# Giving SyncE's 52 single-row steps to GpSimd's gathers in a graph kernel

**Profiler page.** One profiled execution on the slowest core, in us unless ns is written; L12 is line 12 of the kernel. 1 busy time (PEld: TensorE's weight loads), 2 busy tenths in 40 slices (PEclk: granted clock), 3 DMA queues, 4 the chain that ended last, 5 costly groups with the idle time before them and its releaser, 6 DMA issues.

```text
span 5397.6 us, 77586 instructions
## 1 busy us (share of the span) xinstructions
PE 3628.0 (67%) x15263; PEld 1746.4 (32%) x15531; DVE 3002.2 (56%) x6735; ACT 1429.0 (26%) x4018; POOL 2905.5 (54%) x3075
## 2 busy tenths in 40 slices
PE   1344553578777777774547778777777777777754
PEld 1233332233333333332413333333333333333323
DVE  1555664566556556554445555555555555555544
ACT  1433443222222222222442222222222222222210
POOL 6455555655555555554655555555554555455546
PEclk6665555799989889887769989998988999898877
DMA  4344322322222222222422222322322223222236
GB/s 131 91 120 115 96 90 95 96 83 91 79 82 79 84 90 79 89 78 90 123 80 87 87 84 89 91 91 85 96 86 85 85 91 90 86 86 86 91 102 172
DMA packets 295496, 503.28 MB, mean 93 GB/s; under 512 B 70564, under 2 KB 212644, under 8 KB 270180
## 3 DMA queue, kind: packets, MB, share of 16 engines
q1 hardware_dynamic: 184068, 294.22, 15.9%
q0 software_dynamic: 97888, 200.72, 14.7%
q10 hardware_dynamic: 13056, 3.37, 0.3%
HBM read 260.17 MB, written 237.86 MB: 92 GB/s over the span
## 4 chain that ended last, share of the span: by engine, by line
SPq 40%; issue 30%; ACTq 12%; PE 5%; another core or an unknown queue 4%; DVE 3%; ACT 3%; DMA 1%; DVEq 1%; POOL 1%; POOLq 0%
SPq L561 33%; ACTq L741 10%; SPq L559 5%; ACTq L756 2%; ACT pT L782 1%; ACT pM L782 1%; SPq L542 1%; DVEq L993 1%; DVEq L879 1%; PE pM L1231 1%; PE pM L1289 1%; PE pM L1290 1%; PE pM L1291 1%; PE pR L1291 0%
## 5 line engine op out<-in xcount | busy, mean ns | idle before, releaser
L646 POOL DMA_INDIRECT G<-h_tab,SRC x1410 | 1333.5, 946 | 1162.6 <-ACT pT L782 509.2
L646 POOL DMA_INDIRECT G<-feat_tab,SRC x1365 | 1297.4, 950 | 1123.5 <-issue 401.2
L1077 DVE TENSOR_SCALAR CP<-pH,kcode 128x1024 bf16<-128x1024 bf16 x1225 | 912.9, 745 | 155.4 <-remote 62.5
L782 ACT ACTIVATE pM<-G,EW 128x128 f32<-128x128 f32 x1440 | 530.8, 371 | 1454.9 <-issue 1349.0
L782 ACT ACTIVATE pT<-G,EW 128x128 f32<-128x128 f32 x1335 | 489.8, 370 | 1476.0 <-issue 1267.8
L1289 PE MATMUL pC<-CP,A 128*128 128x512 bf16 x1246 | 505.7, 406 | 253.7 <-DVE CP L1077 133.7
L999 DVE SCALAR_TENSOR_TENSOR S<-S,M,pT 128x128 f32<-128x128 f32 x782 | 271.4, 347 | 675.5 <-DMA scan<-S 294.3
L996 DVE SCALAR_TENSOR_TENSOR S<-S,C,pT 128x128 f32<-128x128 f32 x782 | 272.1, 348 | 671.7 <-DMA scan<-S 305.7
L1289 PE MATMUL pM<-CP,A 128*128 128x512 bf16 x1150 | 465.8, 405 | 227.0 <-DVE CP L1077 137.1
L1077 DVE TENSOR_SCALAR U<-pR,kcode 128x1024 bf16<-128x1024 bf16 x735 | 547.7, 745 | 51.5 <-PE pM L1291 21.2
L1290 PE MATMUL pC<-CP,A 128*128 128x512 bf16 x1248 | 504.3, 404 | 22.5 <-issue 15.9
(11 more groups left out here) (204 smaller groups left out, 4217.2 us busy)
## 6 DMA issues: line engine op xcount, KB each, us to landing
scan<-S SPq DMA_DIRECT2D x97, 1032.0 KB
scan<-S SPq DMA_DIRECT2D x97, 1024.0 KB
GP<-h_tab SPq DMA_DIRECT2D x3456, 0.5 KB
GA<-h_tab ACTq DMA_DIRECT2D x3328, 0.5 KB
GA<-feat_tab ACTq DMA_DIRECT2D x3200, 0.5 KB
GP<-feat_tab SPq DMA_DIRECT2D x3200, 0.5 KB
G<-h_tab,SRC POOLq DMA_INDIRECT x1410
G<-feat_tab,SRC POOLq DMA_INDIRECT x1365
```

Source lines behind the costliest of these rows:

```text
L646: pool.indirect_dma_start(out=dst, out_offset=None, in_=table, in_offset=bass.IndirectOffsetOnAxis(ap=idx, axis=0)).then_inc(s, 16)
L782: act.activation(scaled(t), v, ACT.Copy, scale=EW[:, t:t + 1]).then_inc(s_mul, 1)
L1077: dve.tensor_scalar(HOT[phase][:, k % NHOT, :], sources(phase).bitcast(BF16), kcode[:, j:j + 1], None, ALU.is_equal).then_inc(s_o2, 1)
```

**Old kernel.**

| what | value |
|---|---|
| time, median of 3 runs | 5379.02 us (5375.77 to 5390.95) |
| the profiled execution's own time | 5399.44 us |
| its span | 5397.6 us |
| PE busy | 3628.0 us (67%) |
| DVE busy | 3002.2 us (56%) |
| POOL busy | 2905.5 us (54%) |
| ACT busy | 1429.0 us (26%) |
| chain that ended last | SPq 40%, issue 30%, ACTq 12%, PE 5% |

**Reference program.**

```python
h = jnp.maximum(_layernorm(x, axis=-1), 0.0)          # x: 12500 x 128
feat = relu(h @ W_pool + b_pool)
w = edge_weight / jnp.maximum(segment_sum(edge_weight, dst), EPS)[dst]   # 200000 edges, sorted by dst
neigh = segment_max(feat[src] * w[:, None], dst)       # phase 0
rst = h @ W1_self + neigh @ W1_neigh + b1
h = relu(rst / jnp.maximum(norm(rst), EPS))
neigh2 = segment_sum(h[src] * w[:, None], dst) / jnp.maximum(deg, 1.0)[:, None]   # phase 1
out = x + relu(h @ W2_self + neigh2 @ W2_neigh + b2)
```

**Patch.** SyncE fetches no rows. Its 25 + 27 steps are gathered by GpSimd like most of the others, in the same ring of 16 slots. The tile GP and its semaphores go; the index table holds only ScalarE's rows. SyncE's block stores and other transfers stay as they are, as do ScalarE's single rows.

```diff
-NGP = 2
-RLP = 32
-PACE = [[28 if phase == 0 and 7 <= b < 37 else 36 for b in range(NB)] for phase in range(2)]
-DUE = [[sum(pace[:b]) for b in range(NB + 1)] for pace in PACE]
...
-ROWS_SP = [(phase, sync_step(phase, m)) for phase in range(2) for m in range(NRP[phase])]
-PAIR = {pt: m for m, pt in enumerate(ROWS_SP)}
 ORDER = [{t: n for n, t in enumerate(steps)} for steps in STEPS]
...
-FETCHED = set(ROWA) | set(ROWS_SP)
+FETCHED = set(ROWA)
 GORD = [(0, t) for t in SEQ if (0, t) not in PAT and (0, t) not in FETCHED] + \
     [(1, t) for t in range(TS) if (1, t) not in PAT and (1, t) not in FETCHED]
...
-        GP = sb("GP", [P, NGP, D])
...
-                if phase == 0:
-                    sp.wait_ge(s_ix, 1)
                 for b in range(NB):
...
-                    fetch_rows(phase, b)
                     m = len(r) if b < NB - 1 else LAST
                     sp.wait_ge(s_cmb, phase * TS + r[0] + m)
...
-            def fetch_rows(phase, b):
-
-                for q in range(DUE[phase][b], min(DUE[phase][b + 1], P * NRP[phase])):
-                    k, p = phase * NRP[0] + q // P, q % P
-                    if p == 0 and k >= NGP:
-                        ph, before = ROWS_SP[k - NGP]
-                        sp.wait_ge(s_mul, ph * TS + before + 1)
-                    if p % RLP == 0:
-                        ahead[:] = [sp.alloc_register(f"prow{k}_{p + r}") for r in range(RLP)]
-                        sp.load(ahead, IX[len(ROWA) + k:len(ROWA) + k + 1, p:p + RLP])
-                    at = sp.snap(ahead[p % RLP], donate=True)
-                    sp.dma_start(GP[p:p + 1, k % NGP, :].bitcast(U8),
-                                 flat[phase][bass.ds(at, 4 * D)].rearrange("(a d) -> a d", a=1))\
-                        .then_inc(s_prow[k % NGP], 16)
...
-                elif (phase, t) in PAIR:
-                    k = PAIR[phase, t]
-                    act.wait_ge(s_prow[k % NGP], 16 * P * (k // NGP + 1))
-                    v = GP[:, k % NGP, :]
```

More of the change, by code:

```diff
@@ L90 @@
 AAT = {pt: m for m, pt in enumerate(ROWA)}
-NGP = 2
-RLP = 32
-PACE = [[28 if phase == 0 and 7 <= b < 37 else 36 for b in range(NB)] for phase in range(2)]
-DUE = [[sum(pace[:b]) for b in range(NB + 1)] for pace in PACE]
[L97 to L103, removed]
-ROWS_SP = [(phase, sync_step(phase, m)) for phase in range(2) for m in range(NRP[phase])]
-PAIR = {pt: m for m, pt in enumerate(ROWS_SP)}
 ORDER = [{t: n for n, t in enumerate(steps)} for steps in STEPS]
-assert all(t < TS and pt not in PAT for pt in ROWA + ROWS_SP for t in pt[1:])
-FETCHED = set(ROWA) | set(ROWS_SP)
+assert all(t < TS and pt not in PAT for pt in ROWA for t in pt[1:])
+FETCHED = set(ROWA)
 GORD = [(0, t) for t in SEQ if (0, t) not in PAT and (0, t) not in FETCHED] + \
@@ L345, in build @@
         s_arow = [sem(f"s_arow{i}") for i in range(NGS)]
-        s_prow = [sem(f"s_prow{i}") for i in range(NGP)]
         s_ixl = sem("s_ixl")
@@ L546, in store_blocks @@
                 sp.dma_start(tab[:, r[LAST]:TS, :], SR[phase][:, (NB - 1) % NS, LAST:len(r), 0:w]).then_inc(s_tail, 16)
-            ahead = []
-            def fetch_rows(phase, b):
-                for q in range(DUE[phase][b], min(DUE[phase][b + 1], P * NRP[phase])):
-                    k, p = phase * NRP[0] + q // P, q % P
-                    if p == 0 and k >= NGP:
-                        ph, before = ROWS_SP[k - NGP]
-                        sp.wait_ge(s_mul, ph * TS + before + 1)
-                    if p % RLP == 0:
-                        ahead[:] = [sp.alloc_register(f"prow{k}_{p + r}") for r in range(RLP)]
-                        sp.load(ahead, IX[len(ROWA) + k:len(ROWA) + k + 1, p:p + RLP])
-                    at = sp.snap(ahead[p % RLP], donate=True)
-                    sp.dma_start(GP[p:p + 1, k % NGP, :].bitcast(U8),
-                                 flat[phase][bass.ds(at, 4 * D)].rearrange("(a d) -> a d", a=1))\
-                        .then_inc(s_prow[k % NGP], 16)
             def load_nodes(g):
@@ L1447 @@
     srcq = np.stack([srcs[:, list(quad_steps(u))].T.reshape(-1) for u in range(QN)])
-    srcr = filled(np.stack([srcs[:, t] for _, t in ROWA + ROWS_SP]), 0, P, 0)
+    srcr = filled(np.stack([srcs[:, t] for _, t in ROWA]), 0, P, 0)
     given = [filled(x, 0, NP, 0), srcs[:, order], srcq, srcr, dstx, filled(edge_weight, 0, EP, 0),
```

**Outcome.** Change in run time: -6.6%.

The changed kernel takes 5032.33 us (median of 8 runs, 5009.21 to 5038.19), beside 5381.15 us for the kernel before in the same comparison: a ratio of 0.9343, 95% interval 0.9326 to 0.9361. That is 349 us less. The forecast was 740 us less.

The account below looks back on a forecast made before the run. With SyncE's rows gone, GpSimd and TensorE were to bound the edge phases, at about 2030 and 2110 us. That is 340 + 400 = 740 us less, giving 4640 us, range 4380 to 5050 us.

Parts of the forecast that it names:

- SyncE's queue was the pace-setter: Both edge phases: SyncE issues about 36 single rows ahead of each block store; VectorE waits 600 us, ScalarE 315 us.
- The price of 52 gathers, 65 us: GpSimd, edge phases: one gather costs 0.95 us and 0.30 us of gap, so 52 are 65 us.
- That GpSimd's waits would take them in: GpSimd waits 1365 us for ScalarE to free slots, so it can take the 52 gathers.
- The floor of GpSimd: Time GpSimd needs for its gathers: 1738 us in phase 0 and 1796 us in phase 1.
- ScalarE's issue gaps as the same queueing: ScalarE's "issue" gaps are probably the queueing behind SyncE's rows, though no row proves it; no size given.
- The pace after the change: Edge phases: GpSimd and TensorE near their limits, floors not reached; about 2030 and 2110 us, 740 us less.
- The floor of TensorE: Phase 1: TensorE is busy 463.68 of 600 us, 77%, which makes a floor of about 1940 us.
- a rival: Edge phases: ScalarE's single rows pace the steps, waits move there, GpSimd's 65 us add: about 5440 us; chance of slower 0.07.

**Why the gain came, and why it was half of what was forecast.**

**SyncE's queue was the pace-setter: right.** The forecast said that block stores stood behind single rows in a full SyncE queue. When SyncE again issued all 6656 rows into a tile that nobody read, while GpSimd gathered the 52 steps, the kernel took 5394.12 us beside 5393.81 us before: the whole gain of 349 us was lost. With half of these rows it took 5021.7 us beside 5348.08 us, 0.939 of the time before, 0.5 points (hundredths of the time before) above the changed kernel's 0.934. So the main cause of the gain is that the issue time of the rows ahead of each store is gone. With up to 36 rows to a block the queue has no slack and VectorE waits 600 us for stores. With half as many SyncE waits 1065 us for blocks, and VectorE's wait is gone.

**The price of 52 gathers, 65 us: right. That GpSimd's waits would take them in: wrong.** With the 52 steps fetched by nobody (they multiply zeros) the ratio was 0.9227 instead of 0.9343, which is 62 us, give or take 24 us. 51 further gathers cost 76 us. So gathers show at their full price, though GpSimd waited 1365 us for slots before the change and 981 us after it. The floor of GpSimd that the forecast used did hold them in full.

**ScalarE's issue gaps as the same queueing: wrong.** The forecast guessed that ScalarE's idle time with no visible reason came from the full queue of SyncE. It did not: before the multiplications it was 1457.1 + 1413.6 = 2871 us before and 1342.7 + 1533.4 = 2876 us after, with SyncE's rows gone. It was mostly the issuing of ScalarE's own rows: with these left out it was 834 us.

**The pace after the change: the term that was mis-sized.** This is the step that failed. The forecast took 2030 and 2110 us for the two phases, 740 us less than before, from floors of GpSimd (1738 us in phase 0) and TensorE (1940 us in phase 1). So it took for granted that GpSimd would be 86% and TensorE 92% in use. The phases took 2204 and 2302 us, 370 us less: GpSimd reached 79% (1738 of 2204 us) and TensorE 81% (1859.55 us busy of 2302). The floor of TensorE was itself some 40 to 70 us too high, as it was scaled up from one busy stretch: over the whole of phase 1 TensorE's records add up to 1868.97 us in the kernel before, and the 155 matmul records missing there (7681 beside 7836 weight loads) add some 35 us at most.

The sum also held no term for ScalarE's own queue. Its 6528 row issues, its register moves and its 408 loads of addresses fill 1712, 533 and 549 us, 2794 us in all, by the summed durations of their records in the trace of the changed kernel. That is 62% of the 4506 us of the edge phases, in bursts, and row issues lie in front of 2935 of the 3126 multiplications. These are the changed kernel's records of the line that issues the rows (ns min/median/max, first and last start):

```profile
L704 ACTq MOVE GA<-h_tab x3328: 2/29/773, 2562.9 to 4769.1; - x196
L704 ACTq DMA_DIRECT2D GA<-h_tab x3328: 2/213/1409, 2562.9 to 4769.2; - x196
```

and of its timeline:

```profile
3300.11 0.37 ACT L741 ACTIVATE pT<-G,EW 128x128 f32<-128x128 f32 x1 [0.27 <-issue]
3300.18 2.66 ACTq L704 DMA_DIRECT2D GA<-h_tab  x3
3302.89 0.37 ACT L741 ACTIVATE pT<-G,EW 128x128 f32<-128x128 f32 x1 [2.41 <-issue]
...
3320.86 0.52 ACTq L704 DMA_DIRECT2D GA<-h_tab  x2
3321.43 0.34 ACT L741 ACTIVATE pM<-pT,EW 128x128 f32<-128x128 f32 x1 [0.30 <-issue]
3321.50 0.82 ACTq L704 DMA_DIRECT2D GA<-h_tab  x3
```

Three rows take 0.82 us at one place and 2.66 us at another, and the next multiplication has to wait for them, since they stand ahead of it in the same queue.

**But ScalarE's queue does not explain the shortfall by itself.** That would be the easy story, as the chain of the changed kernel gives it 30%. The run with ScalarE's rows taken out and nothing in their place refutes it: it reached 0.9448 of the time before, slower than the changed kernel's 0.9343. ScalarE then waited 2143 us for VectorE instead of 259 us, TensorE's share of the chain rose from 18% to 53%, and the mean granted clock was 0.826 instead of 0.842. The lower clock made TensorE busy some 72 us longer for the same matmuls, beside a kernel at a clock of 0.843 (the one with half the unread rows). Whether this is what made the kernel 57 us slower was not tested.

Why the clock was lower stays open too. On the page "TensorE: Matmul & The Clock Gate", section "HAM oscillation — how this bites in real kernels", the Trainium skill says that waits of TensorE between its matmuls can throttle its clock again and again. The traces don't show more such waits here: from 400 us on TensorE is idle for 1081 us, 521 us of it in 112 stretches of over 2 us, beside 1129 us, 662 us of it in 147 such stretches, in the changed kernel. The clock fell about as often (163 and 164 times), but it was at 1.2 GHz for 1766 us instead of 1586 us.

With a third of the matmuls gone by which TensorE picks rows out of SBUF the gain was 76 us, and ScalarE's queue rose to 45% of the chain. When this was done and ScalarE's rows were gathered by GpSimd too, the ratio was 0.9424. With the 1.4 points for 51 gathers taken off that is 0.928, no better than the 0.920 of the shorter picks alone. VectorE then had 39% of the chain, and a release that the profile ties to nothing on this core had 24%.

So after the change no part is at its limit, and the record names several that hold up the steps: ScalarE's queue, TensorE's picks, GpSimd's gathers, VectorE, and stalls in issue that no wait explains. The chain's shares suggest that they bind by turns, but the run with two of them eased shows that two do not make up the limit. GpSimd's gathers are the one part whose price showed in full both ways, and no run took many of them away. What the common rest is, and how much of the missing 390 us is due to the unexplained stalls, stays open. The time fell into the range of the forecast, 4380 to 5050 us, only at its slow end, because the sum took the slowest engine to be 86 to 92% in use where 79 and 81% were reached.

The forecast named a rival: ScalarE's rows pace the steps and the waits only move to them, giving 5440 us. It was wrong. The kernel became 349 us faster, VectorE's waits for ScalarE before combining went from 667 to 621 us, and only the share of ScalarE's queue in the chain rose, from 12% to 30%.

**What to carry to other kernels.**

A DMA queue in which a large store stands behind many small transfers can cost little until their issue time fills the interval between stores, and much beyond it: here half of the rows, up to 18 to a block, cost 0.5% of the time before, and all of them, up to 36, cost 6.5%. When the engine that paces a kernel is relieved, count for every other engine its instruction queue too (issues, register moves and register loads, by the mean and not by the median), not only its busy time: ScalarE was 28% busy, and its issues, moves and loads took 62% of the phases, partly beside that. Don't take an engine for 86 or 92% in use where it shares short buffers with others; here 79 and 81% were reached. And a share of the chain is no promise: taking out the queue that had 30% of it made this kernel slower.

**What the runs showed of the hardware.**

- Issue is not steady. On ScalarE and SyncE a register move has a median of 29 ns and reaches 1463 ns in the kernel before, and a row issue has 213 and 228 ns and reaches 1477 ns. The long ones lie mostly near 0.7 us and come in clusters: a move or row issue of over 0.5 us is 9.3% of ScalarE's records in the changed kernel (1219 of 13056, 1031 of them between 0.65 and 0.85 us) and makes 886 of its 2245 us. In one stretch of the kernel with ScalarE's rows given to GpSimd and a third of the pick matmuls left out, TensorE's matmuls, else 0.22 us apart, start 2.1 and 2.8 us apart. The cause was not found: the long ones do not come with the fetches of TensorE's instructions, of which 122 packets are recorded, about 40 us apart (9.4% of these long records of ScalarE lie within 2 us of one, and 10.3% of all its records), and the number of long ones on ScalarE hardly changed when SyncE's rows went (1299 before, 1219 after).
- A load of 16 registers from SBUF takes 1.3 us in the median and up to 4.2 us.
- Issuing single rows from two engines at once hardly slowed ScalarE: its row issues summed to 1745 us beside SyncE's rows and to 1712 us without them. In the Trainium skill, page "DMA: Bandwidth & Descriptors", section "Issuing engines are not separate DMA queues", a second engine is said to save only "the time on the sequencer it takes to initiate the DMA, which is usually small relative to the DMA itself". For rows of 512 bytes that time was the bottleneck here: in the kernel before SyncE took 21.0 us for one run of 36 rows and 29.6 us for one of 35.
- The same matmuls ran at a different mean granted clock as other engines' work changed: 0.842 in the changed kernel, 0.826 with ScalarE's rows left out. With a third of the pick matmuls left out it was 0.791.
